# Sixteen tile numbers per load, quads of transposed selectors, and three banks for sums, in the edge passes of a four-layer graph network

### What does this kernel compute?

```python
x = x + L0(relu(layernorm(x)))       # segment_sum(adj_val * (h @ W)[col], row)
x = x + L1(relu(layernorm(x)))       # MLP with two graph convolutions
x = x + L2(relu(layernorm(x)))       # two weighted graph convolutions
h = relu(layernorm(x))
proj_s, proj_t = h @ W_s.T, h @ W_t.T
z = proj_s[src] + proj_t[dst]
z = where(z >= 0, z, 0.2 * z)
e = (z @ W_attn.T)[:, 0]
m = segment_max(e, src)              # pass 1 over the edges
e_exp = exp(e - m[src])
denom = segment_sum(e_exp, src)
alpha = e_exp / denom[src]
msg = h[src] * alpha[:, None]        # pass 2 over the edges
x = x + segment_sum(msg, dst) @ W_fc.T + b_fc
```

### Which lines change?

Four things change. The tile numbers of a round are loaded into sixteen registers at once, at the first step of the round, on VectorE and TensorE, in all seven passes. In both attention passes four selectors are transposed into bank 4 in a row and copied out by one ScalarE instruction into one of two sets of four buffers. In pass 2 the sums rotate over banks 5, 6 and 7, and VectorE adds a sum one step later than before. The staging of indices, the building of selectors and the additions take other places in the step.

```diff
@@ -912,9 +912,13 @@
             return nc.vector.tensor_scalar(sel[:, r % NSEL, :], iota_n[:, 0:P], col(local, c, 1, 128),
                                            col(weight, c, 1, 128), ALU.is_equal, ALU.mult)
 
+        tiles_on = {eng: [eng.alloc_register(f"tile{r}") for r in range(GROUP)] for eng in (nc.vector, nc.tensor)}
+
         def tile_of(eng, tile_i, it, r):
 
-            return eng.value_load(col(tile_i, it * GROUP + r, 1, 1), min_val=0, max_val=TILES - 1)
+            if r % GROUP == 0:
+                eng.reg_load(tiles_on[eng], col(tile_i, it * GROUP + r, GROUP, 1))
+            return eng.snap(tiles_on[eng][r % GROUP], min_val=0, max_val=TILES - 1)
 
         bias_spread, bias_added = sem("bias_spread"), sem("bias_added")
         spreads = [0]
@@ -1473,7 +1477,9 @@
 
         WPT = D + 2
-        turned_sel = [acc[0:P, q, WPT:WPT + SLOTS] for q in range(NPS)]
+        QUAD = 4
+        first_turned = 2 * NPS + HALF
+        turned_sel = [acc[0:P, first_turned + q, WPT:WPT + SLOTS] for q in range(2 * QUAD)]
         a_built, a_turned, a_copied, expanded, zed, scored = (sem(f"att_{s}") for s in (
             "built", "turned", "copied", "expanded", "zed", "scored"))
 
@@ -1488,25 +1494,31 @@
                 .broadcast_to([128, 2, 2, P])
             return nc.vector.tensor_tensor(out, nodes, own, test).then_inc(a_built, 4)
 
-        def turn(pe, it, r, before):
-
-            pe.wait_ge(a_built, it * GROUP + (before + r + 1))
-            nc.tensor.transpose(bank[4 + r % 2][0:P, 0:SLOTS], own_sel[r % GROUP], ident[:, :]).then_inc(a_turned, 1)
-
-        def copy_turned(act, it, r, before, flip):
-            act.wait_ge(a_turned, it * GROUP + (before + r + 1))
-            wait_if(act, expanded, it * GROUP + (before + r + 1 - NPS))
+        def turn_four(pe, it, r, before):
+
+            pe.wait_ge(a_built, it * GROUP + (before + r + QUAD))
+            wait_if(pe, a_copied, it * (GROUP // QUAD) + ((before + r) // QUAD))
+            for k in range(QUAD):
+                last = nc.tensor.transpose(bank[4][0:P, k * SLOTS:(k + 1) * SLOTS], own_sel[(r + k) % GROUP], ident[:, :])
+            last.then_inc(a_turned, 1)
+
+        def copy_four(act, it, r, before, flip):
+
+            quad = it * (GROUP // QUAD) + (before + r) // QUAD
+            act.wait_ge(a_turned, quad + 1)
+            wait_if(act, expanded, it * GROUP + (before + r - QUAD))
+            s = first_turned + r % (2 * QUAD)
+            out, in_ = acc[0:P, s:s + QUAD, WPT:WPT + SLOTS], bank[4][0:P, :].rearrange("p (a b) -> p a b", a=QUAD)
             if flip:
-                nc.scalar.activation(turned_sel[r % NPS], bank[4 + r % 2][0:P, 0:SLOTS], ACT.Identity,
-                                     bias=ones[0:P, 0:1], scale=-1.0).then_inc(a_copied, 1)
+                nc.scalar.activation(out, in_, ACT.Identity, bias=ones[0:P, 0:1], scale=-1.0).then_inc(a_copied, 1)
             else:
-                nc.scalar.activation(turned_sel[r % NPS], bank[4 + r % 2][0:P, 0:SLOTS], ACT.Copy).then_inc(a_copied, 1)
+                nc.scalar.activation(out, in_, ACT.Copy).then_inc(a_copied, 1)
 
         def expand(pe, own_rows, tile, it, r, uses, before, width, on_pe):
-            pe.wait_ge(a_copied, it * GROUP + (before + r + 1))
+            pe.wait_ge(a_copied, it * (GROUP // QUAD) + (before + r) // QUAD + 1)
             pe.wait_ge(arrived[r % GROUP], arrival(it, r, uses))
             wait_if(pe, scored, it * GROUP + (before + r + 1 - NPS))
-            last = nc.tensor.matmul(bank[r % NPS][:, 0:WPT], turned_sel[r % NPS], at(own_rows, tile, 0, WPT),
+            last = nc.tensor.matmul(bank[r % NPS][:, 0:WPT], turned_sel[r % (2 * QUAD)], at(own_rows, tile, 0, WPT),
                                     start=True, stop=not on_pe)
             if on_pe:
                 last = nc.tensor.matmul(bank[r % NPS][:, 0:WPT], ident[:, :], gathered(width, r, 0, WPT),
@@ -1532,13 +1544,12 @@
 
-        LEAD = 2 * QUARTER
+        LEAD = 2 * QUARTER - 1
 
         def is_ahead(it, r):
 
-            return r % QUARTER == 0 and not (isinstance(it, int) and it * GROUP + r < GROUP - LEAD)
-
-        QUAD = 4
+            return r % QUARTER == 1 and not (isinstance(it, int) and it * GROUP + r + LEAD < GROUP)
+
         o = flat.shape[1] - 4 * CHUNKS
         grid = [acc[:, NPS + q, WPT:WPT + P] for q in range(NPS)]
         csq = flat[:, o:o + CHUNKS]
@@ -1582,8 +1593,8 @@
                 def step(it, r):
                     if valid(it, r + 1):
                         expand(pe, acc, tile_of(pe, src_tile_i, it, r + 1), it, r + 1, uses1, 0, WPT, True)
-                    if valid(it, r + 3):
-                        turn(pe, it, r + 3, 0)
+                    if r % QUAD == 0 and valid(it, r + 4):
+                        turn_four(pe, it, r + 4, 0)
                     if valid(it, r - 4):
                         turn_grid(it, r - 4)
                 pe.wait_ge(rows_built, 4)
@@ -1593,7 +1604,7 @@
                                                    row[:, j * PART:(j + 1) * PART], ident[0:TILES, 0:TILES])
                 last.then_inc(rows_turned, 1)
                 pe.wait_ge(rows_built, 5)
-                run_steps(pe, 3, 4, step)
+                run_steps(pe, 4, 4, step)
 
             @block.scalar
             def _(act):
@@ -1615,8 +1626,8 @@
                     stage_quarter(act, dst_idx, 0, r, scored, 0)
 
                 def step(it, r):
-                    if valid(it, r + 2):
-                        copy_turned(act, it, r + 2, 0, True)
+                    if r % QUAD == 1 and valid(it, r + 3):
+                        copy_four(act, it, r + 3, 0, True)
                     if valid(it, r - 3):
                         make_grid(it, r - 3)
                     if is_ahead(it, r):
@@ -1625,14 +1636,13 @@
                     if half < 2 and valid(it, r - 7 - half):
                         exps(it, r - 7 - half, 2 * half)
                         exps(it, r - 7 - half, 2 * half + 1)
-                run_steps(act, 2, 9, step)
+                run_steps(act, 3, 9, step)
 
             @block.vector
             def _(dve):
                 def build(it, r):
-                    if r % 4 == 0:
-                        wait_if(dve, gridded, it * GROUP + (r + 4 - GROUP))
-                        build_four(src_loc, it, r, ALU.not_equal)
+                    wait_if(dve, gridded, it * GROUP + (r + QUAD - GROUP))
+                    build_four(src_loc, it, r, ALU.not_equal)
 
                 def score(it, r):
                     wait_if(dve, gridded, it * GROUP + (r + 1 - GROUP))
@@ -1657,8 +1667,8 @@
                     last = valid(it, r - 6) and (r - 6) % QUAD == QUAD - 1
                     if last:
                         largest(it, r - 6)
-                    if valid(it, r + 8):
-                        build(it, r + 8)
+                    if r % QUAD == 2 and valid(it, r + 6):
+                        build(it, r + 6)
                     if last:
                         negate(it, r - 6)
                 dve.wait_ge(tile_id_made, 1)
@@ -1749,6 +1759,12 @@
 
         WSRC = WPT + 1 + D
+
+        def sum_bank(r):
+
+            s = r % GROUP
+            return bank[5 + (1 if s == GROUP - 1 else s % 3)][0:P, 0:D]
+
         lowered, exped, weighed = (sem(f"weigh_{s}") for s in ("lowered", "exped", "weighed"))
         uses2, before = passes[0], sums[0]
         passes[0] += 1
@@ -1760,21 +1776,23 @@
             @block.tensor
             def _(pe):
                 def multiply(it, r):
+                    s = r % GROUP
+                    ago = 2 if s in (1, GROUP - 1) else 4 if s in (0, 2) else 3
                     pe.wait_ge(weighed, it * GROUP + (r + 1))
-                    wait_if(pe, added, it * GROUP + (before + r - 1))
-                    nc.tensor.matmul(bank[6 + r % 2][0:P, 0:D], own_sel[r % GROUP],
+                    wait_if(pe, added, it * GROUP + (before + r + 1 - ago))
+                    nc.tensor.matmul(sum_bank(r), own_sel[r % GROUP],
                                      gathered(WSRC, r, WPT, WPT + D), start=True, stop=True).then_inc(summed, 1)
 
                 def step(it, r):
                     if valid(it, r + 1):
                         expand(pe, hbuf, tile_of(pe, dst_tile_i, it, r + 1), it, r + 1, uses2, CHUNKS, WSRC, r % 2 == 0)
-                    if valid(it, r + 3):
-                        turn(pe, it, r + 3, CHUNKS)
+                    if r % QUAD == 0 and valid(it, r + 4):
+                        turn_four(pe, it, r + 4, CHUNKS)
                     if valid(it, r - 4):
                         multiply(it, r - 4)
                 spread_biases(pe, (bfc_r[0:1, :],), 7)
                 pe.wait_ge(bias_added, spreads[0])
-                run_steps(pe, 3, 4, step)
+                run_steps(pe, 4, 4, step)
 
             @block.scalar
             def _(act):
@@ -1797,13 +1815,13 @@
                 def step(it, r):
                     if valid(it, r - 2):
```

(18 more changed lines are left out.)

### What does the profiler show before the change?

How to read it: one execution, slowest core, us unless ns; L and a number is a source line. 1 busy time by engine, 2 the same in 40 slices (tenths; PEclk the granted TensorE clock), 3 DMA queues, 4 the chain that set the end, 5 groups by cost and what they waited for, 6 DMA issues and landing times. The chain is left out here.

```text
span 4971.1 us, 95013 instructions
## 1 busy us (share of the span) xinstructions
PE 4298.2 (86%) x14285; PEld 2478.9 (50%) x14286; DVE 3290.7 (66%) x9215; ACT 1575.1 (32%) x5824; POOL 3115.2 (63%) x3148
## 2 busy tenths in 40 slices
PE   2999899948999988888978898788988999799996
PEld 1666455525555422222453334333347777577775
DVE  5676889977888657775345555655545666477775
ACT  5533222232222210000230001000026777566665
POOL 2884677736777447774037775677727777366664
PEclk9999999979999999999985556665579999899998
DMA  2100333323333257774023333333324333266665
GB/s 80 28 2 8 90 98 99 99 69 100 98 96 95 79 147 210 210 209 139 0 67 105 104 105 96 99 104 105 105 65 124 102 104 103 81 185 187 186 187 149
DMA packets 212831, 536.40 MB, mean 108 GB/s; under 512 B 57350, under 2 KB 88288, under 8 KB 212759
## 3 DMA queue, kind: packets, MB, share of 16 engines
q0 software_dynamic: 173600, 492.91, 35.8%
q1 hardware_dynamic: 35338, 41.28, 2.6%
q10 hardware_dynamic: 3820, 1.43, 0.1%
HBM read 501.79 MB, written 33.38 MB: 108 GB/s over the span
## 5 line engine op out<-in xcount | busy, mean ns | idle before, releaser
L898 POOL DMA_INDIRECT G<-table,stage x2080 | 2008.4, 966 | 1193.9 <-issue 666.9
L961 PE MATMUL bank<-G,sel 128*125 128x256 f32 (+2 forms) x4160 | 1874.7, 543 | 214.0 <-DMA G<-table,stage 107.4
L961 PEld LDWEIGHTS bank<-G,sel 128*125 128x125 f32 x4160 | 827.4, 230 | 1342.9 <-DVE sel L912 450.7
L995 DVE TENSOR_TENSOR acc<-bank,acc 125x257 f32 (+2 forms) x1248 | 641.2, 514 | 443.7 <-PE bank L961 348.0
L1215 PE MATMUL bank<-G,acc 125*128 125x416 f32 x1600 | 719.0, 530 | 155.9 <-ACT acc L1251 84.5
L898 POOL DMA_INDIRECT G<-table_src,stage x416 | 402.0, 966 | 254.5 <-DVE stage L878 153.9
L870 ACT ACTIVATE stage<-src_idx 128x4 int32 (+1 forms) x416 | 82.6, 201 | 1503.7 <-PE bank L961 1465.4
L1251 ACT ACTIVATE acc<-acc,G 125x128 f32<-125x128 f32 x800 | 281.6, 392 | 781.3 <-DVE acc L1225 772.5
L898 POOL DMA_INDIRECT G<-table_pt,stage x416 | 406.5, 977 | 129.3 <-issue 127.0
L1215 PEld LDWEIGHTS bank<-G,acc 125*128 125x128 f32 x1600 | 270.1, 189 | 298.6 <-issue 178.1
L1528 DVE SCALAR_TENSOR_TENSOR G<-bank,wa_b 128x258 f32<-128x258 f32 x624 | 264.4, 424 | 203.1 <-PE bank L1512 195.6
(11 more groups left out here) (280 smaller groups left out, 5679.4 us busy)
## 6 DMA issues: line engine op xcount, KB each, us to landing
G<-table,stage POOLq DMA_INDIRECT x2080, 2.8
G<-table_pt,stage POOLq DMA_INDIRECT x416, 2.8
G<-table_src,stage POOLq DMA_INDIRECT x416, 3.4
table<-acc SPq DMA_DIRECT2D x25, 250.0 KB
table<-acc SPq DMA_DIRECT2D x50, 125.0 KB
records_s<-acc POOLq DMA_INDIRECT x225, 2.6
table_pt<-hbuf SPq DMA_DIRECT2D x25, 126.0 KB
table_src<-acc SPq DMA_DIRECT2D x1, 3149.4 KB
```

Source lines behind the costliest of these rows:

```text
L898: pool.indirect_dma_start(gathered(width, r), None, table, bass.IndirectOffsetOnAxis(ap=stage[:, r:r + 1], axis=0))\
L961: nc.tensor.matmul(bank[r % NPS][0:P, 0:width], sel[:, r % NSEL, :], gathered(width, r), start=True, stop=True).then_inc(summed, 1)
L995: nc.vector.tensor_tensor(row, summed_in, row, ALU.add).then_inc(added, 1)
```

### How fast was the old version?

| what | value |
|---|---|
| median of three runs | 4968.95 us |
| profiled execution, its own time | 4972.78 us |
| span of the profile | 4971.1 us |
| TensorE busy | 4298.2 us (86%) |
| VectorE busy | 3290.7 us (66%) |
| ScalarE busy | 1575.1 us (32%) |
| GpSimd busy | 3115.2 us (63%) |
| mean granted TensorE clock | 0.879 of full speed |
| indirect gathers of the sum passes / pass 1 / pass 2 | 2080 / 416 / 416 |

### Did it help?

Run time went down by 1.9%.

Four runs of the changed kernel took 4871.20 to 4883.14 us, median 4876.3 us; four of the kernel before 4966.28 to 4973.63 us, median 4968.9 us. The ratio is 0.9813, with a 95% interval of 0.9800 to 0.9825: 92.6 us faster. The forecast was 4927 us, between 4900 and 4953: the direction holds, and the gain was over twice the 42 us forecast.

A forecast was written before the change was run, and what follows sets the result against it. GpSimd's gathers were taken to bound six of seven edge passes, and pass 2 too after the change. Nothing was counted elsewhere; 42 us of pass 2's possible 47 came off, giving 4927 us, between 4900 and 4953.

The forecast's parts named there:

- Step 1: Six of seven edge passes: GpSimd's gathers set the pace, 1.25 to 1.36 us a step; relief of other engines counts nothing.
- Step 2: Pass 2: with three ties removed, GpSimd paces at about 1.30 us a step, not 1.41; 47 us free, 42 taken.
- Step 3: Passes 1 and 2: sixteen-register loads block VectorE's and TensorE's queues, adding 54 us, ending at 5023 us; chance of slower 0.05.

### Why was the prediction right in direction and wrong in size?

The main cause, outright: the register loads, one tile number a step, stood in the in-order queues of VectorE and TensorE, and loading sixteen numbers at once took them out. With that part alone the kernel took 4859.55 us, against 4972.45 us before and 4876.3 us with the whole change; with everything but that part it took 4976.5 us. The whole gain is the loads', and the other parts cost some 17 us of it back.

What a load costs is in the profile, on lines of the sequencers that no busy time counts. The view of the load's line, before, 4500 to 4900 us in pass 2 (PEldq and DVEq are the queues of TensorE and VectorE; min/median/max ns of one):

```profile
L917 PEldq FUSED_REGOPS  x547: 46/151/151, 4500.1 to 4899.9; - x183
L917 DVEq FUSED_REGOPS  x547: 53/190/190, 4500.5 to 4899.7; - x183
L917 DVEq TENSOR_LOAD <-dst_tile_i x283: 298/304/330, 4500.5 to 4899.8; - x142
L917 PEldq TENSOR_LOAD <-dst_tile_i x282: 297/302/337, 4500.2 to 4898.8; - x141
```

And in the kernel after, whole run:

```profile
L920 DVEq TENSOR_LOAD <-dst_tile_i x130: 1096/1101/1130, 1116.8 to 4826.4; - x130
...
L920 PEldq TENSOR_LOAD <-dst_tile_i x26: 1102/1107/1124, 4295.7 to 4816.0; - x26
...
L921 DVEq FUSED_REGOPS  x1877: 51/51/58, 545.0 to 4816.2; - x188
```

One number took 0.30 us to load on VectorE, with two register instructions of 0.19 and 0.05 us and a check of 0.02 us behind it: 0.57 us in all, and 0.52 us on TensorE. Sixteen took 1.10 us, 0.07 us each, and about 0.05 us of register instructions at a use. That takes some 0.4 us a step out of each queue.

**Step 1, "six of seven passes are paced by GpSimd, so count nothing for them": this step failed.** The two passes with asides (the first two sum passes, in which the engines also sort targets and weights) gave 43.6 us, and the stretch behind them 7.8 us. The step holds for the three plain sum passes, which did not move (518.8 us after, 519.4 us before, for the first of them), and within some 6 us for pass 1. It is wrong for the two passes with asides. They ran at 1.32 and 1.35 us a step (547.2 and 559.0 us for 415 steps) where GpSimd makes a gather in 1.25 us in the plain passes, and in the rows of the second of them the difference stood: 1.36 against 1.25 us. It was passed over because all of GpSimd's idle time there is called issue. Stretches of the kernel before, GpSimd's part and then ScalarE's of the same timeline (start, duration, instruction, idle before it):

```profile
1307.66 0.95 POOL L898 DMA_INDIRECT G<-table,stage  x1 [0.30 <-issue]
1309.25 0.94 POOL L898 DMA_INDIRECT G<-table,stage  x1 [0.64 <-issue]
1310.49 0.95 POOL L898 DMA_INDIRECT G<-table,stage  x1 [0.30 <-issue]
1311.74 0.95 POOL L898 DMA_INDIRECT G<-table,stage  x1 [0.30 <-issue]
1312.99 1.30 POOL L898 DMA_INDIRECT G<-table,stage  x1 [0.30 <-issue]
1314.99 0.94 POOL L898 DMA_INDIRECT G<-table,stage  x1 [0.69 <-issue]
...
1308.25 0.19 ACT L870 ACTIVATE stage<-src_idx 128x4 int32 x1
...
1313.68 0.40 ACT L1251 ACTIVATE acc<-acc,G 125x128 f32<-125x128 f32 x1 [3.77 <-DVE acc L1225]
1313.99 0.19 ACT L870 ACTIVATE stage<-src_idx 128x4 int32 x1
```

The pauses of 0.64 and 0.69 us stand at the head of a quarter. The staging copies end at 1308.44 and 1314.18, and the gathers behind the pauses start 0.81 us later each time. From 1200 to 1600 us there are 39 pauses over 0.5 us, and 37 of them end 0.80 to 0.82 us after a staging copy; the other two (1.07 and 1.93 us, each at the second gather of a quarter) are of unknown cause. With the loads of sixteen alone there is none. In the kernel with two loads a step, where the pauses grew to several us and the profile names the staging, the gap is the same 0.81 us. So these pauses were waits for the staging, put down to issue because the copy ended before the last gather did. The staging was late because ScalarE takes its work in order and had waited 3.77 us for VectorE's selectors. VectorE was late by its loads: a second single load a step lengthened the two passes by 245 and 244 us, 0.59 us a step, and with sixteen numbers a load on VectorE alone they took 531.5 and 531.4 us, as with the whole change.

Over the two whole passes GpSimd's idle time fell from 141.4 and 146.4 us to 126.6 and 126.4 us, which is 34.8 of the 43.6 us. The rest are shorter gathers, most of them in the second pass. The gather of 1.30 us above started while VectorE ran an instruction of 0.68 us with two SBUF inputs (1312.79 to 1313.48); all such gathers of that pass together took 12.8 us more than 0.946 us each before, and 4.3 us more with the whole change. The loads took 0.4 us a step out of VectorE's queue and only 0.04 and 0.07 us a step came back, because the gathers themselves, at 1.28 us a step, stood right behind.

The wait for the staging stands in GpSimd's sequencer ahead of the gather, and its record is 17 ns long:

```profile
L897 POOLq EVENT_SEMAPHORE  x1: 17/17/17, 1308.5 to 1308.5; - x1
```

The Trainium skill, Perfetto Trace Analysis, section on per-engine timelines, says that of an instruction which the sequencer itself runs only the execution is reported, and neither its wait nor the spread of its semaphore. The trace agrees: this record starts 0.03 us after the staging copy ended at 1308.44, as all 72 of its kind from 1200 to 1600 us do behind theirs, and the wait itself is in no row.

**Step 2, "pass 2 comes down to GpSimd's own pace, 42 to 47 us": right in size by luck, for the wrong reason.** Pass 2 lost 43.5 us in the changed kernel. The prediction took three ties for the cause: the addition that waited for its sum, the single copies of selectors, and the register load. With the loads alone pass 2 became 49.3 us shorter; with the other two ties taken away and single loads it became 4.5 us longer. Before, VectorE waited 38.5 us of 400 for the sum, which looked like the tie of the addition. More than half of it came from TensorE being late: with TensorE's loads alone changed it fell to 17.0 us, with no change to banks or additions. TensorE's queue bounded pass 2 first (29.6 us came free by its loads alone), then VectorE's (1.0 us alone, 19.7 us once TensorE's was free).

**Step 3, the way to a slower kernel: a load of sixteen blocks a queue for 4.5 us a round.** The prediction priced sixteen numbers at sixteen times the 0.28 us of idle issue that stood ahead of TensorE's weight load. The load took 1.10 us, and with it alone no pass became longer.

**What the rest of the change cost back.** With the loads and the quads (four selectors transposed and copied at a time, built and staged at new places in the step) pass 1 took 536.7 us, with the loads alone 527.6. Of these 9.1 us, 5.6 are longer gathers (406.8 against 401.2 us busy over the pass). Another 3.4 are pauses: three of 2.24, 0.88 and 1.18 us in the first 40 us of the pass, ended by the staging copy, where the loads alone have no pause over 0.4 us.

In the stretch from 3750 to 4150 us, 56 of 311 gathers took over 1.05 us with quads and 10 of 316 without, and every one of these started while VectorE was building four selectors, an instruction of 0.67 us. With quads:

```profile
3904.82 1.11 POOL L898 DMA_INDIRECT G<-table_pt,stage  x1 [0.30 <-issue]
3906.23 0.95 POOL L898 DMA_INDIRECT G<-table_pt,stage  x1 [0.30 <-issue]
...
3904.43 0.67 DVE L1495 TENSOR_TENSOR acc<-iota_n,src_loc 128x500 f32<-128x500 f32 x1
```

The gather under the building takes 1.11 us, the next 0.95 us. The change did not make such starts more frequent: over the pass 75 gathers started during a building with quads, and 97 without. They come earlier in it. With the loads alone 56 of them had 0.1 to 0.2 us of the building left and took 0.03 us more than 0.946 us (median); with quads 62 had 0.2 to 0.4 us left and took 0.14 to 0.22 us more; in the kernel before, 23 had 0.5 to 0.6 us left and took 0.42 us more. So a gather was lengthened by about the rest of the building less 0.1 us. No run moved the building alone, so this reading is supported by the traces and not isolated. The Trainium skill, GPSIMD Engine Reference, section Key points, states that GpSimd shares its SBUF interfaces with VectorE and contends with instructions that have two SBUF inputs; the building of four is one of these, and the trace agrees, with the sizes just given.

The three banks and the later addition lengthened pass 2 from 537.6 to 543.4 us. Of these 5.8 us, 3.0 are longer gathers (90 over 1.05 us against 51) and 2.8 are longer pauses. In the rotation two steps of a round wait for the addition of the step two before (`ago = 2`), and the addition now comes a step later, so that TensorE waits for VectorE: 23.1 us of 400 in the changed kernel, and no such row with loads and quads. How much of the 5.8 us this wait makes was not tried by itself.

### What carries over to other kernels?

Before one trusts that an engine paces a stage because its idle time is all "issue", compare its time a step with the same engine's time a step in a stage that is plainly its own. Here it was 1.36 against 1.25 us; the change gave back 0.08 of that 0.11 us, and the 43.6 us from the two passes are most of the missed gain. Look at what the queues do besides work: a register load at every step counts as nothing busy, and with the register arithmetic behind it, it held the queues of two engines for over half a microsecond a step. When a change has several parts, price each by the wait that would be left if only the others were made; here the loads gained 113 us and the other parts took 17 us of it back.

### What did the runs show of the hardware?

- A register load from SBUF took 0.30 us for one number and 1.10 us for sixteen, on VectorE and TensorE alike. A second single load a step on VectorE cost 0.59 us.
- A gather on GpSimd took 0.946 us with 0.30 us to the next, whether it moved rows of 256, 257 or 512 numbers (sum passes), 258 (pass 1) or 515 (pass 2); it started 0.81 us after the staging copy it had waited for.
- A gather that started while VectorE ran an instruction of 0.67 us with two SBUF inputs was longer by about what was left of that instruction less 0.1 us: 0.42 us more with 0.5 to 0.6 us left, 0.03 us more with 0.1 to 0.2 us left.
- A semaphore instruction on GpSimd's sequencer that waited for a staging copy was recorded as 17 ns, 0.03 us behind the copy's end; the wait itself was in no row.
